# Gated linear attention beside a top-2 expert layer on one core: the experts' down-projection as three fp16 products in place of one fp32 product

## The chip, the cores and the metric

One core of one Trainium2 chip runs the whole program in one launch. Its engines are TensorE (matmuls, weight loads), VectorE, ScalarE and GpSimd, and SyncE starts most transfers. The metric is the device time of that core in microseconds. The trace names the engines PE (PEld for weight loads), DVE, ACT, POOL and SP.

## The reference

The input is 32 x 256 tokens of 128 numbers. Each is normalized, then goes two ways, and the two results are multiplied onto it. The attention way is a gated linear recurrence of 16 heads over 256 steps. The other way is a layer of eight experts of which each token takes its two best:

```python
logits = tokens @ router_w.T
topk_vals, topk_idx = jax.lax.top_k(logits, TOP_K)
weights = jax.nn.softmax(topk_vals, axis=-1)
h = jnp.einsum('td,edf->etf', tokens, w1)      # 128 -> 256, each expert
h = jax.nn.gelu(h, approximate=False)
out_all = jnp.einsum('etf,efd->etd', h, w2)    # 256 -> 128, the down-projection
output = jnp.sum(weights[:, :, None] * gathered, axis=1)
...
x = x + s * _silu(ffn(xn))                     # s: the attention's result
```

## The kernel before, in words

The 8192 tokens are 64 tiles of 128, four tiles to a block, 16 blocks. The program has four stretches.

First, tokens are loaded, normalized and routed, and GpSimd sends each token's row to a place in device memory that is set aside for its pair of experts (`send`, L394, 64 indirect transfers). All tokens that need the same two experts then lie together, in at most `SLOTS` = 91 units of up to 128 tokens.

Second, `step(k)` runs for k = 0 to 14, with eight places e = 0 to 7 in each. Every engine has its own list, written out by the same loops (TensorE L1169, ScalarE L553, VectorE L936, GpSimd L415), and the engines meet at semaphores only. `units(k, e, ahead)` says which unit an operation at a place belongs to: from step 3 on, place e of step k brings unit 8(k - 3) + e, and `ahead` shifts an operation to earlier or later places. A unit goes through these operations:

- the slot is loaded, turned on TensorE three places ahead (`turn_slots`, at odd places, two units at once), and split by VectorE into fp16 halves (`keep_slots`);
- `up` (L1122) multiplies by w1 in three fp16 products, high by high, high by low, low by high: 2 experts x 2 halves of the hidden width x 3 = 12 matmuls of 128 columns;
- `gelu` (L531) on ScalarE writes `h_act` in fp32;
- `down` (L1135), one place later, multiplies by w2 in fp32: 4 matmuls;
- `weigh_first` on ScalarE, `add_second` on VectorE weigh and add the two experts' results; for two units at a time `silu_tanh` and `silu_of` follow, and `send_back` on GpSimd scatters the rows to the buffer `mixed` in device memory, four places behind `up`.

The numbers of a unit's experts are read on TensorE's own queue by `read_experts` (L1118), one place ahead; the weights' columns are addressed by these registers. Between the units stand the attention's parts of block k and its neighbours: four projections a step (`project`, places 1, 2, 4, 5), `past_sums` and a state product at place 1, `states` at 1 to 4, `cross` at 3, `decay` at 5, `turn_go` at 2, the output projection `out_proj` (L1155, four fp32 matmuls) at 7. At place 6 ScalarE needs other functions: `exponentials` (L495) loads another table, works, and loads the first one again (L579).

Third, w1 is split into fp16 halves on the way: ScalarE copies the high half, VectorE subtracts (`split_w1`, L675). w2 is loaded into `w2_sb` and used as it is.

Last, the blocks of `mixed` are loaded into 14 landing places `back` (five of their own, the rest in tiles that are free by then, L151 to L155), gated on GpSimd or VectorE (`gate_back`), added to the tokens (`add_back`, L869) and stored. `load_back` (L273) reuses a place once the sum that read it is done.

Of the kernel before, what the change touches and what calls it, by code (L numbers as in the profile page):

```python
# [5 lines left out]
ALU = mybir.AluOpType  # L6
ACT = mybir.ActivationFunctionType
# [40 lines left out]
BACK = 5  # L48


def gla_moe_kernel(nc, x, Wq, Wk, Wg1, Wg2, Wv, Wg, bg, Wo, router_w, w1, w2, out):
# [9 lines left out]
    with ExitStack() as ctx:  # L61
# [24 lines left out]
        w2_sb = [sb(f"w2_sb{f}", [P, EXPERTS * P]) for f in range(FH)]  # L86
# [17 lines left out]
        gate_t = sb("gate_t", [P, TILES, P])  # L104


        with ExitStack() as early:
# [37 lines left out]
        h_act = [sb(f"h_act{i}", [P, 512]) for i in range(3)]  # L145
# [6 lines left out]
        late_home = [w2_sb[f][:, c * 512:(c + 1) * 512] for f in range(FH) for c in range(2)]  # L152
        late_home += [w[f][:, :].bitcast(F32) for w in (w1_hi, w1_lo) for f in range(FH)]
        late_home.append(h_act[2][:, :])
# [5 lines left out]
        x_loaded = [sem(f"x_loaded{b}") for b in range(blocks)]  # L160
        w_small, w1_loaded, w2_loaded, pad_stored = sem("w_small"), sem("w1_loaded"), sem("w2_loaded"), sem("pad_stored")
        consts, pad_made, tokens_made, w1_high, w1_split = (
            sem("consts"), sem("pad_made"), sem("tokens_made"), sem("w1_high"), sem("w1_split"))
# [26 lines left out]
        slot_turned, slot_high, slot_t_done, up_done, gelu_done, down_done = (  # L190
            sem("slot_turned"), sem("slot_high"), sem("slot_t_done"), sem("up_done"), sem("gelu_done"), sem("down_done"))
        ya_done, mix_done, mix_t_done, silu_done = sem("ya_done"), sem("mix_done"), sem("mix_t_done"), sem("silu_done")
        mixed_out = [sem(f"mixed_out{i}") for i in range(RING)]
        back_loaded = [sem(f"back_loaded{i}") for i in range(len(back))]
# [36 lines left out]
        def _(sp):  # L231
            def load_x(b):
                for c in range(2):
                    t = TILES * b + 2 * c
                    sp.dma_start(xs[:, t:t + 2, :], xb[b, c]).then_inc(x_loaded[b], 16)
# [10 lines left out]
            for f in range(FH):  # L246
                sp.dma_start(w2_sb[f][:, :].rearrange("p (e d) -> p e d", d=P),
                             w2[:, f * P:(f + 1) * P, :].rearrange("e p d -> p e d")).then_inc(w2_loaded, 16)
# [24 lines left out]
            def load_back(n):  # L273
                wait(sp, summed, n - len(back) + 1)
                sp.dma_start(back[n % len(back)], gb[ORDER[n]]).then_inc(back_loaded[n % len(back)], 16)
# [47 lines left out]
        def gate_back(eng, b, done):  # L323
            n = ORDER.index(b)
            eng.wait_ge(attn_done, b + 1)
            eng.wait_ge(back_loaded[n % len(back)], 16 * (n // len(back) + 1))
# [4 lines left out]
        def _(pool):  # L331
# [117 lines left out]
        def _(act):  # L449
# [81 lines left out]
            def gelu(u):  # L531
                wait(act, up_done, u + 1)
                wait(act, down_done, u - 2)
# [737 lines left out]
```

## Time and profile before

| | us |
|---|---|
| median of 3 runs (lowest, highest) | 530.62 (530.53, 532.39) |
| profiled execution | 529.62 |
| its span, first to last instruction | 527.7 |
| busy in the span: TensorE, VectorE, ScalarE, GpSimd | 396.2, 342.3, 274.1, 290.8 |

Time in the three runs is that of whole executions; the trace is one further execution, and all its times count from the start of its span. A line number such as L1140 belongs to the kernel before. A row's "idle before, releaser" tells what ended the engine's idle time; "issue" is time in which the engine waited for nothing that the profile shows. Matmuls overlap, so a busy TensorE is not one at its peak; an fp32 matmul whose operands are both data appears as two records.

### The profile page before, as it was taken

Reading aid. Unit: us, or ns where it says so; the run is one execution under the profiler, and the core shown is the slowest. Engines: PE = TensorE matmul, PEld = TensorE weight load, DVE = VectorE, ACT = ScalarE, POOL = GpSimd, SP = SyncE. Lnnn points to the kernel's source line nnn. Section 1 sums busy time; section 2 is a strip of 40 time slices with the busy share of each in tenths; the row PEclk is TensorE's granted clock in tenths of the full one; section 3 lists DMA queues with packets and bytes.
Section 4 is the critical chain, followed back from the end, with each engine's and each line's share of the span. In section 5 each row is a group of like instructions: output and inputs, shape, how many; then the busy total and the mean of one; then the engine's idle time right before and its main releaser. Section 6 shows DMA issues by size and latency. Waiting matters only on the chain.

```text
span 527.7 us, 11632 instructions
## 1 busy us (share of the span) xinstructions
PE 396.2 (75%) x3037; PEld 273.9 (52%) x3037; DVE 342.3 (65%) x806; ACT 274.1 (52%) x602; POOL 290.8 (55%) x320
## 2 busy tenths in 40 slices
PE   0434443787798998989898989999898989877532
PEld 0223321223466676757676676767576767644221
DVE  7878887745765656646574746566565747375995
ACT  0745534524648465565747474756556474734110
POOL 4443777877315537272736455463728274557791
PEclk9999999856999999999999999999999999998755
DMA  5835111332201111111011111111111110006427
GB/s 152 261 99 145 54 57 52 106 110 71 56 24 34 39 37 42 37 38 47 28 48 32 42 38 47 31 42 37 37 43 37 42 31 26 18 25 226 139 78 204
DMA packets 49852, 35.76 MB, mean 68 GB/s; under 512 B 6729, under 2 KB 45266, under 8 KB 49794
## 3 DMA queue, kind: packets, MB, share of 16 engines
q1 hardware_dynamic: 44834, 24.77, 16.9%
q0 software_dynamic: 4960, 10.27, 6.2%
q8 instruction: 31, 0.51, 0.4%
q14 instruction: 27, 0.22, 0.2%
HBM read 16.87 MB, written 18.14 MB: 66 GB/s over the span
## 4 chain that ended last, share of the span: by engine, by line
PE 52%; POOL 14%; issue 14%; DVE 9%; ACT 6%; SPq 2%; DMA 1%; ACTq 0%; DVEq 0%; POOLq 0%
PE y_ps L1140 15%; POOL slots L398 12%; PE state_ps L1071 9%; PE h_ps L1130 4%; PE h_ps L1132 3%; PE h_ps L1131 3%; PE turn_ps L1113 3%; ACT L496 2%; DVE xs L876 2%; PE misc_ps L1014 2%; PE misc_ps L1015 2%; PE misc_ps L1016 2%; DVE stats L646 2%; PE misc_ps L1079 2%; PE misc_ps L1050 1%
## 5 line engine op out<-in xcount | busy, mean ns | idle before, releaser
L412 POOL DMA_INDIRECT mixed<-silu,slot x91 | 89.4, 982 | 155.5 <-DVE silu L902 142.9
L1140 PE MATMUL y_ps<-w_sb,h_act 128*128 x728 | 101.5, 283 | 7.2 <-ACT h_act L534 7.2
L1140 PEld LDWEIGHTS y_ps<-w_sb,h_act 128*128 128x128 f32 x728 | 88.4, 192 | 10.5 <-issue 8.8
L892 DVE SCALAR_TENSOR_TENSOR mix<-y_ps,slot,ya 128x128 f32<-128x128 f32 x91 | 31.9, 351 | 86.3 <-ACT ya L539 86.3
L398 POOL DMA_INDIRECT slots<-row,place_u x64 | 66.2, 1034 | 27.7 <-issue 19.2
L534 ACT ACTIVATE h_act<-h_ps 128x512 f32<-128x512 f32 x91 | 54.4, 598 | 48.8 <-PE h_ps L1132 48.6
L1071 PE MATMUL state_ps<-kv,tri 128*128 128x512 f32 x120 | 70.2, 669 | 6.7 <-DVE qs L834 5.2
L473 ACT ACTIVATE proj<-misc_ps 128x448 f32<-128x448 f32 x64 | 34.6, 541 | 76.0 <-PE misc_ps L1050 74.5
L1130 PE MATMUL h_ps<-slot_t,w_hi 128*128 128x128 f16 x364 | 71.2, 221 | 3.7 <-issue 2.0
L1131 PE MATMUL h_ps<-slot_t,w_hi 128*128 128x128 f16 x364 | 70.6, 219 | 0.0
L1132 PE MATMUL h_ps<-slot_t,w_lo 128*128 128x128 f16 x364 | 70.6, 219 | 0.0
L298 POOL TENSOR_TENSOR kv<-k_dec,proj 128x512 f32<-128x512 f32 x56 | 63.5, 1141 | 1.3 <-PE h_ps L1071 0.6
L834 DVE TENSOR_TENSOR qs<-state_ps,q_dec 128x512 f32<-128x512 f32 x58 | 40.1, 691 | 22.3 <-PE state_ps L1071 15.9
L539 ACT ACTIVATE ya<-y_ps,slot 128x128 f32<-128x128 f32 x91 | 33.6, 369 | 26.8 <-PE y_ps L1140 26.8
L1130 PEld LDWEIGHTS h_ps<-slot_t,w_hi 128*128 x364 | 35.2, 97 | 14.6 <-issue 9.2
L842 DVE TENSOR_REDUCE o<-qs 128x128 f32<-128x512 f32 x60 | 41.2, 686 | 2.0
L1131 PEld LDWEIGHTS h_ps<-slot_t,w_hi 128*128 x364 | 35.5, 98 | 3.9 <-issue 3.6
L1132 PEld LDWEIGHTS h_ps<-slot_t,w_lo 128*128 x364 | 35.3, 97 | 0.3
L454 ACT ACTIVATE row<-xs,shift,rstd 128x128 f32<-128x128 f32 x64 | 26.1, 482 | 14.7 <-DVE shift L668 14.7
L883 DVE CAST slot_t<-turn_ps 128x256 f16<-128x256 f32 (+1 forms) x46 | 19.3, 420 | 16.5 <-PE h_ps L1132 15.6
L1071 PEld LDWEIGHTS state_ps<-kv,tri 128*128 128x128 f32 x120 | 21.5, 211 | 14.6 <-issue 12.5
L1113 PE MATMUL turn_ps<-ident,slot 128*128 128x128 f32 x91 | 19.7, 295 | 11.9 <-issue 10.8
(259 smaller groups left out, 788.9 us busy)
## 6 DMA issues: line engine op xcount, KB each, us to landing
slot<-slots SPq DMA_DIRECT2D x91, 65.5 KB, 1.8
xs<-in_L_attn_inputs_dram SPq DMA_DIRECT2D x32, 128.0 KB, 2.6
out_dram<-xs SPq DMA_DIRECT2D x32, 128.0 KB, 1.9
slots<-pad SPq DMA_DIRECT2D x55, 65.5 KB
back<-mixed SPq DMA_DIRECT2D x7, 256.0 KB, 3.0
mixed<-silu,slot POOLq DMA_INDIRECT x91, 2.3
w_raw<-in_L_ffn_w_dram SPq DMA_DIRECT2D x1, 1024.0 KB, 7.2
w_sb<-in_L_ffn_w_dram SPq DMA_DIRECT2D x2, 512.0 KB, 8.5
```

The costliest lines, as they stand in the source:

```text
L298: eng.tensor_tensor(kv[i][:, :].rearrange("p (h v k) -> p h v k", h=HEADS, v=DV), kk, vv, ALU.mult).then_inc(kv_done, 1)
L398: pool.indirect_dma_start(slots[:, :], bass.IndirectOffsetOnAxis(place_u[:, t:t + 1], 0), row[:, t, :], None).then_inc(sent[t // TILES], 16)
L412: pool.indirect_dma_start(mixed[:, :], bass.IndirectOffsetOnAxis(slot[u % RING][:, TOKEN:TOKEN + 1].bitcast(U32), 0), silu[u // 2 % SILU][ ...
L534: act.activation(h_act[u % 3][:, :], h_ps[u % 2][:, :], ACT.Gelu).then_inc(gelu_done, 1)
L834: dve.tensor_tensor(qs[i % 2][:, :].rearrange("p (h v k) -> p h v k", h=HEADS, v=DV), bank[:, :].rearrange("p (h v k) -> p h v k", h=HEADS ...
L842: dve.tensor_reduce(o_of(b)[:, i, :].rearrange("p (h v) -> p h v", h=HEADS), qs[i % 2][:, :].rearrange("p (h v k) -> p h v k", h=HEADS, v= ...
L1071: pe.matmul(bank[:, :], tri[:, :], kv[i][:, :], start=True, stop=True).then_inc(state_done, 1)
L1113: i = pe.transpose(turn_ps[:, u % 2 * P:(u % 2 + 1) * P], slot[u % RING][:, 0:P], ident[:, :])
L1130: pe.matmul(dst, w1_hi[f][:, w], xh, start=True, stop=False)
L1131: pe.matmul(dst, w1_hi[f][:, w], xl, start=False, stop=False)
L1132: m = pe.matmul(dst, w1_lo[f][:, w], xh, start=False, stop=True)
L1140: m = pe.matmul(y_ps[u % 2][:, i * P:(i + 1) * P], h_act[u % 3][:, (2 * i + f) * P:(2 * i + f + 1) * P], w2_sb[f][:, bass.ds(experts[u][i] ...
```

## The change

`w2` is loaded in four pieces into the four tiles `kv`, which the attention needs only later, and is split into `w2_hi` and `w2_lo` ahead of the units, by four copies of ScalarE and four subtractions of VectorE. `gelu` runs twice on the same input, once into `h_act` in fp32 and once into `h_hi` in fp16; VectorE's new `split_h` writes the rest, `h_lo`, in fp16. `down` makes three fp16 products of these, 12 matmuls in place of 4. It stands two places behind `up`, not one, and all that follows a unit is one place later too. Three landing places are lost at the end (11 in place of 14), and a block's loads share one semaphore.

```diff
-BACK = 5
+BACK = 3
...
+        w2_raw = kv
...
-        h_act = [sb(f"h_act{i}", [P, 512]) for i in range(3)]
+        h_act = [sb(f"h_act{i}", [P, 512]) for i in range(2)]
+        h_hi = [sb(f"h_hi{i}", [P, 512], F16) for i in range(3)]
+        h_lo = [sb(f"h_lo{i}", [P, 512], F16) for i in range(3)]
...
-                    u = units(k, e, -4)
+                    u = units(k, e, -5)
                     if u is not None:
                         send_back(u)
...
             def gelu(u):
                 wait(act, up_done, u + 1)
+                wait(act, h_split, u - 1)
                 wait(act, down_done, u - 2)
-                act.activation(h_act[u % 3][:, :], h_ps[u % 2][:, :], ACT.Gelu).then_inc(gelu_done, 1)
+                act.activation(h_act[u % 2][:, :], h_ps[u % 2][:, :], ACT.Gelu).then_inc(h_whole, 1)
+                act.activation(h_hi[u % 3][:, :], h_ps[u % 2][:, :], ACT.Gelu).then_inc(gelu_done, 1)
...
+            for f in range(FH):
+                for h in range(2):
+                    act.activation(w2_hi[f][:, h * 512:(h + 1) * 512], w2_raw[2 * f + h][:, :], ACT.Copy).then_inc(w2_high, 1)
...
+            def split_w2():
...
+                        dve.tensor_tensor(w2_lo[f][:, c], w2_raw[2 * f + h][:, :], w2_hi[f][:, c], ALU.subtract).then_inc(w2_split, 1)
...
+            def split_h(u):
+                wait(dve, h_whole, u + 1)
+                wait(dve, gelu_done, u + 1)
+                wait(dve, down_done, u - 2)
+                dve.tensor_tensor(h_lo[u % 3][:, :], h_act[u % 2][:, :], h_hi[u % 3][:, :], ALU.subtract).then_inc(h_split, 1)
...
                     if units(k, e, -1) is not None:
-                        add_second(units(k, e, -1))
-                    u = units(k, e, -3)
+                        split_h(units(k, e, -1))
+                    if units(k, e, -2) is not None:
+                        add_second(units(k, e, -2))
+                    u = units(k, e, -4)
...
             def down(u):
-                wait(pe, gelu_done, u + 1)
+                wait(pe, h_split, u + 1)
                 wait(pe, mix_done, u - 1)
                 for i in range(2):
+                    w = bass.ds(experts[u][i], P)
+                    dst = y_ps[u % 2][:, i * P:(i + 1) * P]
                     for f in range(FH):
-                        m = pe.matmul(y_ps[u % 2][:, i * P:(i + 1) * P], h_act[u % 3][:, (2 * i + f) * P:(2 * i + f + 1) * P],
-                                      w2_sb[f][:, bass.ds(experts[u][i], P)], start=(f == 0), stop=(f == FH - 1))
+                        c = slice((2 * i + f) * P, (2 * i + f + 1) * P)
+                        pe.matmul(dst, h_hi[u % 3][:, c], w2_hi[f][:, w], start=(f == 0), stop=False)
+                        pe.matmul(dst, h_hi[u % 3][:, c], w2_lo[f][:, w], start=False, stop=False)
+                        m = pe.matmul(dst, h_lo[u % 3][:, c], w2_hi[f][:, w], start=False, stop=(f == FH - 1))
                 m.then_inc(down_done, 1)
...
-                    if units(k, e, -1) is not None:
-                        down(units(k, e, -1))
+                    if units(k, e, -2) is not None:
+                        down(units(k, e, -2))
```

TensorE's list at one place of a step, from the down-projection to the reads of the expert table, in the kernel before. An ISA or REGISTER_ALU row computes an address; TENSOR_LOAD is a read of the table.

```order
L1140 ISA [waits mix_done,gelu_done]
L1140 MATMUL y_ps<-w_sb,h_act 128x128
L1140 REGISTER_ALU
L1140 MATMUL y_ps<-w_sb,h_act 128x128
L1140 ISA
L1140 MATMUL y_ps<-w_sb,h_act 128x128
L1140 REGISTER_ALU
L1140 MATMUL y_ps<-w_sb,h_act 128x128
L1119 TENSOR_LOAD expert_at
L1119 ISA x2
L1119 TENSOR_LOAD expert_at
L1119 ISA x2
```

The same place in the changed kernel, its first half: the two products of the first expert's halves. The second expert's repeat these ten rows without the wait.

```order
L1172 REGISTER_ALU [waits mix_done,h_split]
L1172 MATMUL y_ps<-w_hi,h_hi 128x128
L1173 REGISTER_ALU
L1173 MATMUL y_ps<-w_lo,h_hi 128x128
L1174 MATMUL y_ps<-w_hi,h_lo 128x128
L1172 REGISTER_ALU
L1172 MATMUL y_ps<-w_hi,h_hi 128x128
L1173 REGISTER_ALU
L1173 MATMUL y_ps<-w_lo,h_hi 128x128
L1174 MATMUL y_ps<-w_hi,h_lo 128x128
```

Four matmuls and four address rows became twelve and eight; the table reads behind them stay as they are.

ScalarE's list at two places of a step, in the kernel before.

```order
L534 ACTIVATE h_act<-h_ps 128x512 [waits down_done,up_done]
L539 ACTIVATE ya<-y_ps,slot 128x128 [waits mix_done,down_done]
L546 ACTIVATE mix_t<-mix 128x256 [waits silu_done,mix_done]
L551 ACTIVATE q_turned<-misc_ps 128x128 [waits crossed,past_summed]
L473 ACTIVATE proj<-misc_ps 128x448 [waits q_done,gate_done,log_g_done,kv_done,proj_done]
```

The same in the changed kernel.

```order
L542 ACTIVATE h_act<-h_ps 128x512 [waits down_done,h_split,up_done]
L543 ACTIVATE h_hi<-h_ps 128x512
L548 ACTIVATE ya<-y_ps,slot 128x128 [waits mix_done,down_done]
L560 ACTIVATE q_turned<-misc_ps 128x128 [waits crossed,past_summed]
L479 ACTIVATE proj<-misc_ps 128x448 [waits q_done,gate_done,log_g_done,kv_done,proj_done]
```

A second gelu stands behind the first, and the tanh of a pair of units has moved to the next place.

## Rows read from the trace of the kernel before

**Rows 1.** Busy time by stretch: start and end, length, then each engine's.
```profile
core 0: us, PE busy (x) PEld busy (x) DVE busy (x) ACT busy (x) POOL busy (x), PEclk, DMA share, GB/s
46.00:130.00 84.00, 50.32 (x296) 23.89 (x296) 60.50 (x180) 37.92 (x77) 64.98 (x63) 0.86 0.29 83
...
309.00:338.00 29.00, 26.45 (x228) 19.80 (x225) 17.37 (x38) 17.55 (x39) 14.93 (x15) 1.00 0.14 39
```
**Rows 2.** Chain of waits, one dense unit: start, us, what.
```profile
270.67 0.06 PE h_ps L1130
...
271.34 0.95 PE y_ps L1140 x8
272.28 0.12 issue
```
**Rows 3.** Groups of instructions, 120 to 490 us.
```profile
L1140 PE MATMUL y_ps<-w_sb,h_act 128*128 x728 | 101.5, 283 | 7.2 <-ACT h_act L534 7.2
...
L534 ACT ACTIVATE h_act<-h_ps 128x512 f32<-128x512 f32 x91 | 54.4, 598 | 48.8 <-PE h_ps L1132 48.6
...
L298 DVE TENSOR_TENSOR kv<-k_dec,proj 128x512 f32<-128x512 f32 x4 | 2.6, 685 | 0.0
```
**Rows 4.** TensorE's waits: total, times, longest.
```profile
PE turn_ps L1113 <- issue: 10.8, 22, 1.2
...
PE misc_ps L1097 <- issue: 7.7, 12, 0.7
...
PE y_ps L1140 <- ACT h_act L534: 7.2, 11, 0.9
```
**Rows 5.** Weight loads in order of time, one step: start, us, line, idle before.
```profile
308.82 0.10 PEld L1130 LDWEIGHTS h_ps<-slot_t,w_hi 128*128 x1
...
309.48 0.10 PEld L1130 LDWEIGHTS h_ps<-slot_t,w_hi 128*128 x1
309.73 0.97 PEld L1166 LDWEIGHTS misc_ps<-wo,go_t 128*128 128x128 f32 x8
...
312.00 0.10 PEld L1130 LDWEIGHTS h_ps<-slot_t,w_hi 128*128 x1 [0.41 <-issue]
...
316.87 0.97 PEld L1140 LDWEIGHTS y_ps<-w_sb,h_act 128*128 128x128 f32 x8
318.64 0.23 PEld L1097 LDWEIGHTS misc_ps<-proj,k_dec 128*64 128x64 f32 x4 [0.80 <-issue]
...
329.82 0.30 PEld L1071 LDWEIGHTS state_ps<-kv,tri 128*128 128x128 f32 x2 [0.26 <-issue]
...
337.26 0.20 PEld L1113 LDWEIGHTS turn_ps<-ident,slot 128*128 128x128 f32 x2 [0.39 <-issue]
```
**Rows 6.** TensorE in order of time, behind the first unit's up-projection.
```profile
141.38 0.22 PE L1132 MATMUL h_ps<-slot_t,w_lo 128*128 128x128 f16 x1
142.84 0.41 PE L1113 MATMUL turn_ps<-ident,slot 128*128 128x128 f32 x2 [1.25 <-issue]
```
**Rows 7.** ScalarE in order of time, around a pair of table loads.
```profile
138.26 1.28 ACT L496 ACT_TABLE_LOAD   x1
...
141.19 1.28 ACT L579 ACT_TABLE_LOAD   x1
...
142.98 0.59 ACT L534 ACTIVATE h_act<-h_ps 128x512 f32<-128x512 f32 x1
143.46 0.63 ACT L512 ACTIVATE gate_t<-proj 128x512 f32<-128x512 f32 x1
```
**Rows 8.** ScalarE and VectorE ahead of the units.
```profile
77.87 0.54 ACT L473 ACTIVATE proj<-misc_ps 128x448 f32<-128x448 f32 x1 [6.56 <-PE misc_ps L1050]
...
98.33 0.43 DVE L685 SCALAR_TENSOR_TENSOR kg_neg<-proj 128x256 f32<-128x256 f32 x1 [1.85 <-ACT proj L473]
```
**Rows 9.** VectorE and GpSimd in the tail.
```profile
505.25 2.74 DVE L876 TENSOR_TENSOR xs<-xs,back 128x512 f32<-128x512 f32 x2
...
510.68 1.63 POOL L327 TENSOR_TENSOR h_act<-h_act,row 128x512 f32<-128x512 f32 x1
```

More of the change, by code:

```diff
@@ L85, in gla_moe_kernel @@
         w1_lo = [sb(f"w1_lo{f}", [P, EXPERTS * P], F16) for f in range(FH)]
-        w2_sb = [sb(f"w2_sb{f}", [P, EXPERTS * P]) for f in range(FH)]
+        w2_hi = [sb(f"w2_hi{f}", [P, EXPERTS * P], F16) for f in range(FH)]
+        w2_lo = [sb(f"w2_lo{f}", [P, EXPERTS * P], F16) for f in range(FH)]
         wo = sb("wo", [P, P])
@@ L151, in gla_moe_kernel @@
         back = [sb(f"back{i}", [P, TILES, P])[:, :, :] for i in range(BACK)]
-        late_home = [w2_sb[f][:, c * 512:(c + 1) * 512] for f in range(FH) for c in range(2)]
-        late_home += [w[f][:, :].bitcast(F32) for w in (w1_hi, w1_lo) for f in range(FH)]
-        late_home.append(h_act[2][:, :])
+        late_home = [w[f][:, :].bitcast(F32) for w in (w2_hi, w2_lo, w1_hi, w1_lo) for f in range(FH)]
         back += [t.rearrange("p (j d) -> p j d", d=P) for t in late_home]
@@ L157, in gla_moe_kernel @@
         o2 = h_act[1][:, :].rearrange("p (t d) -> p t d", d=P)
-        x_loaded = [sem(f"x_loaded{b}") for b in range(blocks)]
+        block_in = [sem(f"block_in{b}") for b in range(blocks)]
         w_small, w1_loaded, w2_loaded, pad_stored = sem("w_small"), sem("w1_loaded"), sem("w2_loaded"), sem("pad_stored")
-        consts, pad_made, tokens_made, w1_high, w1_split = (
-            sem("consts"), sem("pad_made"), sem("tokens_made"), sem("w1_high"), sem("w1_split"))
+        consts, pad_made, tokens_made, w1_high, w1_split, w2_high, w2_split = (
+            sem("consts"), sem("pad_made"), sem("tokens_made"), sem("w1_high"), sem("w1_split"), sem("w2_high"),
+            sem("w2_split"))
         wprep, wprep_pe, split_done, bg_split = sem("wprep"), sem("wprep_pe"), sem("split_done"), sem("bg_split")
@@ L274, in load_back @@
                 wait(sp, summed, n - len(back) + 1)
[L275 removed]
+                sp.dma_start(back[n % len(back)], gb[ORDER[n]]).then_inc(block_in[ORDER[n]], 16)
             def store(n):
@@ L591, in _ @@
                                ACT.Copy).then_inc(w1_high, 1)
+            act.wait_ge(w2_loaded, 16 * 2 * FH)
+            for f in range(FH):
+                for h in range(2):
+                    act.activation(w2_hi[f][:, h * 512:(h + 1) * 512], w2_raw[2 * f + h][:, :], ACT.Copy).then_inc(w2_high, 1)
             for i in range(TILES):
@@ L679, in split_w1 @@
                                       w1_hi[f][:, :].rearrange("p (e n) -> p e n", n=P), ALU.subtract).then_inc(w1_split, 1)
+            def split_w2():
+                for f in range(FH):
+                    for h in range(2):
+                        c = slice(h * 512, (h + 1) * 512)
+                        dve.wait_ge(w2_high, 2 * f + h + 1)
+                        dve.tensor_tensor(w2_lo[f][:, c], w2_raw[2 * f + h][:, :], w2_hi[f][:, c], ALU.subtract).then_inc(w2_split, 1)
             def negative_abs(n):
@@ L1181, in step @@
                         out_proj(k - 2, misc_ps[1])
-                    if units(k, e, -1) is not None:
-                        down(units(k, e, -1))
+                    if units(k, e, -2) is not None:
+                        down(units(k, e, -2))
                     if units(k, e, 1) is not None:
```

23 lines of the change are left out of this document (12 added, 11 removed).

## The prediction

> **What bounds the kernel now.** I read the table of stretches first. From 46 to 130 us GpSimd sends rows (65.0 us of spans in 84 us) and TensorE is busy 50.3; from 138 to 470 us the 91 units run, and in a typical step of theirs TensorE is busy 26.4 of 29 us, VectorE 17.4, ScalarE 17.6, GpSimd 14.9, at a granted clock of 1.00, the 2.4 GHz level [rows 1]. The 58 us behind that are the tail. So the units decide, and TensorE in them. But "busy" hides two limits there, and I looked at both.
>
> The array. In the chain of waits a dense unit shows twelve fp16 matmuls of the up-projection from 270.67 to 271.34, 0.67 us, then eight fp32 passes of the down-projection in 0.95 us [rows 2]. Each of the down-projection's four matmuls is recorded as two: 728 = 91 x 8 [rows 3].
>
> The issue. In the table of waits TensorE's transposes of slots idle 10.8 us in 22 cases and the products of `past_sums` 7.7 us in 12 cases for "issue", nothing that another engine does; for ScalarE's gelu it idles 7.2 us in 11 cases [rows 4]. The weight loads in order of time show why. At 316.87 the down-projection starts, its passes are loaded in 0.97 us, and the next load comes only at 318.64, 1.77 us later [rows 5]: between them stand the two reads of the expert table (`read_experts`), for which the sequencer is held. The same pair takes 1.74 to 1.86 us in all eleven steps. At 329.82 and at 337.26 the loads wait for issue again [rows 5]. From 318.64 to 329.82 TensorE issued three units and their neighbours, from 329.82 to 337.26 two more. The places where it looks dense in between are thus not ahead of the sequencer by much: a lead won on the 512-column products is spent on the next table read. **I read the unit phase as paced by TensorE's instruction issue, with the array just hidden below it.**
>
> **The change part by part.**
>
> Fewer passes in the array, more instructions. Twelve fp16 matmuls replace eight fp32 passes. In the array that saves 0.95 - 0.67 = 0.28 us per unit, taking the up-projection's twelve of the same shape as their price [rows 2]. In the issue it adds four matmuls and four register instructions, as the order shows. Their price: at 308.82 an up-projection starts behind an issue wait and hands over to the next operation at 309.73, 0.91 us for twelve matmuls and seven register instructions (0.91 to 0.97 in eleven steps) [rows 5]. The output projection, four fp32 matmuls like the down-projection's, goes with a down-projection and its table reads from 309.73 to 312.00, 2.27 us; less the 1.77 us above, it costs 0.50 us itself [rows 5]. That is 0.50 / 8 = about 0.06 per recorded matmul with its waits, and leaves (0.91 - 12 x 0.0625) / 7 = 0.02 per register instruction. Four and four more: 4 x 0.0625 + 4 x 0.02 = 0.33 us per unit, an estimate.
>
> Bounds of that. The first unit has an up-projection and a table read but no down-projection: its last matmul starts at 141.38, the next instruction comes at 142.84, idle for issue 1.25 [rows 6]. At most 1.46 us are thus reads, so an old down-projection issues in at least 1.77 - 1.46 = 0.31; a new one in at most 0.94; the difference is at most 0.63 us. From below: an old one in at most 0.70 (0.50 and four register instructions at the 0.05 by which a group of three stands off), a new one in at least 0.84 (0.91 without the hand-over's waits): 0.14 us. I take 0.33, since the output projection has the same four matmuls. 91 units: 91 x 0.33 = +30 us, with ends 13 and 57.
>
> A rule on this. The four groups of three inside the issue-paced up-projection start from 308.82 to 309.48, a mean of 0.22 us apart, against 0.167 in the dense case [rows 2, 5]. The Trainium skill, "TensorE: Matmul & The Clock Gate", in "Part 2: What happens when you issue a matmul", has the sequencer spend about 62 ns on each MATMUL where it decodes in ucode, and names this the bound where array work is shorter. The row agrees, at 0.22 / 3 = 73 ns with register work in it. By the page alone, an estimate, four more MATMULs make 91 x 4 x 0.062 = 23 us instead of 30, and the sum below would be 547.
>
> Down-projection one place later. After the table loads of ScalarE the down-projection at place 0 waits for gelu, 7.2 us over the run [rows 4]. In the new order it takes the unit before, whose gelu was done ahead of the loads; the next one that must wait is the up-projection at place 1. The two loads and what lies between hold ScalarE from 138.26 to 142.47, 4.2 us [rows 7]. With 1.1 for a double gelu before and behind, 0.6 for its two small operations and 0.3 for the start, it has the next unit 7.3 us after the up-projection of place 6. The issue up to that waiting up-projection: an old down-projection is 0.50 + 4 x 0.02 = 0.58, so the reads are 1.77 - 0.58 = 1.19 and a new one 0.91. Place 6 has 2.1 of these left; place 7 has transposes 0.25, up 0.91, output projection 0.50 and 2.1 again; place 0 has 0.91 and 2.1; place 1 transposes 0.25: 9.1 us. ScalarE is back first, so the wait goes: -7.2 us. If it doesn't, nothing comes back here.
>
> Second gelu on ScalarE. Two such passes back to back start 0.48 us apart [rows 7]: 8 x 0.48 = 3.9 us per step on 17.6 busy of 29 [rows 1]. It has room; outside the stretch behind the table loads I cost it at 0.
>
> VectorE splits. `split_h` writes 128x512 from two SBUF operands; the nearest row of VectorE's is the 128x512 product at 685 ns [rows 3]. 8 x 0.65 = 5.2 us on 17.4 of 29 [rows 1]: 22.6, below the 31 us of a step that I expect. The split has a whole place for itself between gelu and the down-projection, and the old two-place ring of `y_ps` is kept. 0 us, cover 8 us per step.
>
> Splitting w2 ahead of the units. Four copies on ScalarE, four subtractions on VectorE. ScalarE idles 6.56 us ahead of the first projection copy at 77.87; VectorE 1.85 us ahead of L685 at 98.33 [rows 8]. The four subtractions (4 x 0.65 = 2.6) overrun the second gap by 0.8 us, while GpSimd's sends last until 130 [rows 1]. 0 us. Were the cover gone it would be 0.8.
>
> Three fewer landing places at the end: 11 loads at once, not 14, so blocks 11 to 15 are loaded once sums have freed a place. GpSimd takes block 13 at 510.68; its load would now wait for the third sum, in the pair of VectorE that starts at 505.25 [rows 9]: sum at 506.6, load some 3 us after, about 510.5. Just in time; block 14 and 15 are wanted later. The last unit also leaves a place later. Together +1 us, between 0 and 3.
>
> Sum: 30 - 7.2 + 1 = +24 on the profiled execution's 529.6 us, 553.4; the median of the runs stands 1.0 above that execution, so **554 us**.
>
> **The rivals.**
>
> Array sets the pace where TensorE shows no idle time (places 2 to 5, 45 units), issue only at 6, 7, 0, 1 (46 units): -45 x 0.28 + 46 x 0.33 - 7.2 = -4.6, 526 us, faster. For it: the chain of waits has array time end to end at those places, "issue" only 0.12 us [rows 2]. Against: the lead is nil again at 329.82 and 337.26, so these places issue no faster than the array works. It decides if at place 4 no issue wait is left. If the array decided in all 91 units, 91 x 0.28 + 7.2 = 33 less: 498.
>
> Issue and array cancel: the extra issue is at its lower end and the dense places absorb it. 46 x 0.14 - 7.2 = -0.8: 530 us. For it: the split between reads and matmuls rests on a subtraction. Against: the output projection's 0.50 repeats in every step.
>
> A new wait behind the table loads: ScalarE, with two gelus per unit, doesn't catch up, and TensorE's up-projection waits where the down-projection did. The 7.2 us stay, and three units per step come 0.48 us late: 3 x 0.48 x 11 = 15.8; 30 + 1 + 15.8: 577 us. For it: 48.6 us of gelu's idle time today show that ScalarE follows TensorE at once [rows 3]. Against: 9.1 us of issue in front of it. It decides if the up-projections show idle time for gelu of 1 us per step.
>
> **How the numbers follow.** Forecast 70%, new wait 14%, array 9%, cancelling 7%. The range of the forecast itself goes from +13 - 7 to +57 - 7: 536 to 581, the ends unlikely. 534 to 577 leaves out the two cases below and the upper part of the third, under 2 in 10. Half a percent, 2.7 us, is about what a measurement of this kernel can tell from no change: faster 0.09, same 0.07, slower 0.84.
>
> **What would show it.** A step of the units longer, 31 us instead of 28.8; TensorE's busy time down by 20 us or more while the span grows; idle time put down to "issue" at every place, ahead of states and projections too; the pair of down-projection and table reads 2.1 us from first to next load, not 1.77; no idle time of the down-projection for gelu. Wrong would be: dense chains with a 0.67 us down-projection and no issue between (the array paced it); idle for h_act or h_lo ahead of `y_ps` or `h_ps` (the new wait); a granted clock below 1.00 in the units, which none of this foresees.

## The result: 566 us, 6.5% slower

| | before | after |
|---|---|---|
| median of 4 runs (lowest, highest), us | 531.36 (530.53, 532.39) | 566.06 (564.62, 566.81) |
| profiled execution, and its span | 529.62, 527.7 | 565.63, 563.9 |
| ratio, 95% interval | | 1.0652 (1.0625, 1.068) |

The forecast was 554 in a range of 534 to 577. The direction and the mechanism it named held. One price in it was split wrongly, one edit that it put at nothing was not free, and the total came out 12 us too low.

In the profile after, the first part (busy time per engine) and the stretch of one step of units, to be set against [rows 1]:

```profile
PE 377.2 (67%) x3401; PEld 254.3 (45%) x3401; DVE 415.9 (74%) x901; ACT 315.7 (56%) x697; POOL 300.2 (53%) x320
```
```profile
264.59:296.25 31.66, 24.88 (x253) 17.83 (x253) 22.90 (x45) 20.64 (x46) 15.67 (x15) 1.00 0.13 35
```

TensorE has 19 us less to do than before (377.2 against 396.2), in a program that takes 36 us longer. Its clock is at 1.00 (2.4 GHz) in the step as before. No other engine is busy throughout either: VectorE, the fullest of the others, has 22.9 of 31.66 us. The waits of TensorE, sums over the run, to be set against [rows 4]:

```profile
PE turn_ps L1142 <- issue: 23.1, 21, 1.3
...
PE misc_ps L1126 <- issue: 13.7, 12, 1.2
...
PE state_ps L1100 <- issue: 9.9, 12, 0.9
...
PE h_ps L1159 <- issue: 9.2, 11, 0.9
...
PE state_ps L1100 <- POOL kv L304: 6.9, 10, 0.8
...
PE misc_ps L1135 <- issue: 6.0, 11, 0.6
...
PE h_ps L1159 <- ACT h_hi L543: 1.3, 1, 1.3
```

Before, nearly all of the idle time for issue stood at two lines [rows 4]; now it stands at every line that can follow the table reads. No down-projection waits for gelu or for its low half. One wait has grown from next to nothing (0.3 us before): that of the state products for GpSimd's `kv`. The pair of down-projection and table reads, as weight loads in order of time (start, us, line, idle before), the answer to 316.87 and 318.64 in [rows 5]:

```profile
304.68 0.10 PEld L1172 LDWEIGHTS y_ps<-w_hi,h_hi 128*128 128x128 f16 x1
304.79 0.10 PEld L1173 LDWEIGHTS y_ps<-w_lo,h_hi 128*128 128x128 f16 x1
304.82 0.10 PEld L1174 LDWEIGHTS y_ps<-w_hi,h_lo 128*128 128x128 f16 x1
304.90 0.10 PEld L1172 LDWEIGHTS y_ps<-w_hi,h_hi 128*128 128x128 f16 x1
305.01 0.10 PEld L1173 LDWEIGHTS y_ps<-w_lo,h_hi 128*128 128x128 f16 x1
...
306.89 0.23 PEld L1126 LDWEIGHTS misc_ps<-proj,k_dec 128*64 128x64 f32 x4 [1.29 <-issue]
```

From first load to next load this is 2.21 us, against 1.77 before (median of eleven steps 2.23, 2.21 to 2.34). That is 0.46 longer, though the down-projection now has less to do in the array.

The rows also show what the 0.46 is made of. In TensorE's list an address instruction stands ahead of every L1172 and every L1173 matmul, and none ahead of L1174. The loads of L1172 and L1173 start 0.11 us apart (304.68, 304.79, 304.90, 305.01), whether an L1174 lies in between or not. So each address instruction with its matmul takes 0.11 us of the issue, and the third matmul takes none that shows. Four address instructions more make 0.45 of the 0.46 us.

Where the 36.2 us of span are: ScalarE's table loads mark the steps (one of them stands at 138.26 in [rows 7]).

```profile
141.84 1.28 ACT L502 ACT_TABLE_LOAD   x1
...
486.39 1.28 ACT L502 ACT_TABLE_LOAD   x1
```

The first is 3.6 us later. From the first to the twelfth it is 344.55 us, before 314.19 (138.26 to 452.45): 30.4 more. The stretch from the thirteenth to the end grew by 2.0 (50.5 to 52.5), and the step between by 0.3.

### The profile page after: what moved, and what is told of

It reads as the page before. It is cut to its first block, busy times and chain, and to the rows that moved or that the text cites. A ratio compares the mean times of both kernels' runs of the same rounds, so it can differ in the third digit from the quotient of the medians.

```text
span 563.9 us, 13008 instructions
## 1 busy us (share of the span) xinstructions
PE 377.2 (67%) x3401; PEld 254.3 (45%) x3401; DVE 415.9 (74%) x901; ACT 315.7 (56%) x697; POOL 300.2 (53%) x320
## 4 chain that ended last, share of the span: by engine, by line
POOL 39%; issue 29%; PE 17%; DVE 13%; SPq 1%; DMA 1%; POOLq 0%; DVEq 0%
POOL slots L404 12%; POOL mixed L418 11%; POOL kv L304 8%; PE state_ps L1100 5%; POOL go L327 2%; POOL q_dec L321 2%; DVE xs L896 2%; POOL k_dec L311 2%; DVE stats L659 2%; DVE qs L854 1%; PE misc_ps L1135 1%; PE h_ps L1159 1%; POOL rstd L398 1%; DVE gate L878 1%; PE y_ps L1173 1%
## 5 line engine op out<-in xcount | busy, mean ns | idle before, releaser
L418 POOL DMA_INDIRECT mixed<-silu,slot x91 | 95.4, 1048 | 154.3 <-DVE silu L928 141.7
L404 POOL DMA_INDIRECT slots<-row,place_u x64 | 68.8, 1075 | 27.7 <-issue 19.2
L1100 PE MATMUL state_ps<-kv,tri 128*128 128x512 f32 x120 | 68.3, 653 | 21.1 <-issue 9.9
L912 DVE TENSOR_TENSOR h_lo<-h_act,h_hi 128x512 f16<-128x512 f32 x91 | 75.8, 833 | 0.0
L1172 PE MATMUL y_ps<-w_hi,h_hi 128*128 x364 | 68.8, 218 | 0.4
L1174 PE MATMUL y_ps<-w_hi,h_lo 128*128 x364 | 68.9, 219 | 0.0
L1173 PE MATMUL y_ps<-w_lo,h_hi 128*128 x364 | 68.9, 218 | 0.0
L304 POOL TENSOR_TENSOR kv<-k_dec,proj 128x512 f32<-128x512 f32 x56 | 61.2, 1099 | 0.7
L543 ACT ACTIVATE h_hi<-h_ps 128x512 f16<-128x512 f32 x91 | 54.2, 596 | 0.0
L1172 PEld LDWEIGHTS y_ps<-w_hi,h_hi 128*128 128x128 f16 x364 | 35.4, 97 | 3.9 <-issue 1.1
```

The costliest lines, as they stand in the source:

```text
L304: eng.tensor_tensor(kv[i][:, :].rearrange("p (h v k) -> p h v k", h=HEADS, v=DV), kk, vv, ALU.mult).then_inc(kv_done, 1)
L404: pool.indirect_dma_start(slots[:, :], bass.IndirectOffsetOnAxis(place_u[:, t:t + 1], 0), row[:, t, :], None).then_inc(sent[t // TILES], 16)
L418: pool.indirect_dma_start(mixed[:, :], bass.IndirectOffsetOnAxis(slot[u % RING][:, TOKEN:TOKEN + 1].bitcast(U32), 0), silu[u // 2 % SILU][ ...
L912: dve.tensor_tensor(h_lo[u % 3][:, :], h_act[u % 2][:, :], h_hi[u % 3][:, :], ALU.subtract).then_inc(h_split, 1)
L1100: pe.matmul(bank[:, :], tri[:, :], kv[i][:, :], start=True, stop=True).then_inc(state_done, 1)
L1172: pe.matmul(dst, h_hi[u % 3][:, c], w2_hi[f][:, w], start=(f == 0), stop=False)
```

## The experiments

The theory: the units are paced by the issue of TensorE's instructions, held by the table reads; the longer list of the down-projection lengthens the issue. Rivals: the array sets the pace; the load on ScalarE and VectorE (a second gelu, a split per unit) does. All medians below are to be set against the kernel before in the same session, 530.6 to 531.3 us.

**The reads made cheap, in the changed kernel.** First the table is read once in all:

```diff
-                experts[u] = [pe.value_load(expert_at[0:1, i * P + u:i * P + u + 1], min_val=0, max_val=P * (EXPERTS - 1)) ...]
+                if not experts:
+                    experts[0] = [pe.value_load(...) ...]
+                experts[u] = experts[0]
```

> The changed kernel with the expert table read once, for the first unit; all others use that unit's two registers, so the matmuls keep their addresses in registers and their number (the experts chosen are then not the reference's). Theory, the issue of TensorE's instructions paces the units and the reads hold it: each unit gives back about 1.2 us (1.19 to 1.28), 91 x 1.2 = 109 us if nothing else stands just below; the step falls from 31.65 us to 22, but VectorE (22.7 us busy per step) and ScalarE (20.8) then stand beside it, so a step of 23 to 26 us and 566 - 12 x 7 = about 480 us (470 to 505). Rival, the array or the other engines set the pace in most places and the reads lie beside their work: at most the 1.2 us at places 6, 7, 0 and 1 of a step go, and what bounds them takes over: 545 to 566 us.

Then one read per unit, for both registers:

```diff
+                _, experts[u] = nc.values_load_multi_w_load_instructions(
+                    expert_at[0:1, :].rearrange("a (i p) -> a i p", p=P)[:, 0:2, u], [mybir.EngineType.PE], min_val=0,
+                    max_val=P * (EXPERTS - 1), skip_runtime_bounds_check_because="the table is made of multiples of 128 below 1024")
```

> The changed kernel with one read of the expert table per unit in place of two: one instruction fills both registers, and the four bound instructions behind the reads are gone. All else, and what is computed, as before. Theory, issue paces the units: the hold of 1.28 us per unit falls to about half, 0.6, so 91 x 0.65 = 59 us less, about 507 us (490 to 530); the pair of down-projection and reads falls from 2.21 to about 1.55 us. If the price is that of a register and not of an instruction: nothing saved on the reads themselves, only on the four bound instructions at some 0.02 to 0.05 each: 548 to 560. Rival, array or other engines pace: 560 to 566.

Measured: 529.46 and 530.46 us. Both give back the whole loss, and neither reaches the 480 or 507 expected. The first edit did more than its text says: with the same two registers for all units the addresses did not change either, and the program has 1980 instructions less (11028 against 13008), 22 for each of 90 units. Six of these are the reads, the other 16 the address instructions. The second edit is the cleaner one: it takes away 5 instructions per unit, one read and four that check bounds, and leaves the addresses. With one read the pair falls from 2.21 to 1.55:

```profile
286.68 0.10 PEld L1173 LDWEIGHTS y_ps<-w_hi,h_hi 128*128 128x128 f16 x1 [1.15 <-issue]
...
288.23 0.23 PEld L1126 LDWEIGHTS misc_ps<-proj,k_dec 128*64 128x64 f32 x4 [0.63 <-issue]
```

So issue did pace the units. The traces' records of TensorE's sequencer divide the gain: of the changed kernel's two reads each takes 0.36 us for the load and 0.29 for the two instructions on its bounds, 1.29 in all, and the one load that fills both registers takes 0.59 (medians). Of the 0.71 us saved, 0.57 are the bound instructions and 0.14 the second load.

What stopped the gain is the next limit: behind ScalarE's table loads TensorE waits for the other engines, in the kernel with the table read once (the first two lines) and with one read per unit (the third), and then its clock drops for a while (last line, one stretch of the second kernel: 0.54 on average, between the 2.4 and the 1.2 GHz level).

```profile
PE h_ps L1161 <- ACT h_hi L543: 26.8, 11, 2.7
PE y_ps L1174 <- DVE h_lo L912: 13.2, 11, 1.3
```
```profile
PE y_ps L1173 <- DVE h_lo L912: 11.0, 11, 1.1
```
```profile
230.84:233.84 3.00, 2.87 (x8) 1.16 (x9) 2.68 (x5) 0.61 (x3) 2.81 (x4) 0.54 0.12 28
```

**One read per unit, in the kernel before** (the same edit).

> The kernel before with one read of the expert table per unit in place of two, the four bound instructions behind them gone, nothing else changed. Theory, issue paces these units too but the array, with its fp32 passes, stands just below: the pair of down-projection and reads falls from 1.77 to about 1.1 us, and the gain is cut off by the array and by the wait for gelu at place 0: 15 to 45 us less, about 500 us. If a read costs by the register: 515 to 525. Rival, array pace in both kernels: 527 to 531, no change.

Measured: 514.54 us, ratio 0.969 (0.9674, 0.9707). Issue paced the kernel before as well. Its pair is now 1.09 us with no idle time; of the 91 down-projections none is followed by idle time for issue over 0.3 us any more, where it was 47 of 91:

```profile
279.75 0.97 PEld L1141 LDWEIGHTS y_ps<-w_sb,h_act 128*128 128x128 f32 x8
280.84 0.20 PEld L1097 LDWEIGHTS misc_ps<-proj,k_dec 128*64 128x64 f32 x4
```

The gain is cut off by the wait for gelu at place 0, which grew from 7.2 to 20.9 us.

**Two products in place of three.**

```diff
-                        pe.matmul(dst, h_hi[u % 3][:, c], w2_lo[f][:, w], start=False, stop=False)
-                        m = pe.matmul(dst, h_lo[u % 3][:, c], w2_hi[f][:, w], start=False, stop=(f == FH - 1))
+                        m = pe.matmul(dst, h_hi[u % 3][:, c], w2_lo[f][:, w], start=False, stop=(f == FH - 1))
```

> The changed kernel with two products in the down-projection, 8 matmuls in place of 12: the product of the low half of h with the high half of w2 is left out. The second gelu, the split on VectorE and all waits stay, as do the register instructions (8 per unit). Theory, issue paces: 91 x 4 x 0.0625 = 23 us less, 543 us; at the 0.46 us per unit by which the pair of down-projection and reads grew (against 0.33 forecast), spread over eight more instructions, 91 x 4 x 0.06 to 0.11 = 21 to 40 us less, 526 to 545. Rival, the load on ScalarE, VectorE and GpSimd (second gelu, splits) makes the longer units and the matmuls nothing: 562 to 566.

Measured: 575.31 us, slower than with three products, which no theory had. One step of it in stretches:

```profile
207.50:210.50 3.00, 2.04 (x20) 1.57 (x20) 0.78 (x4) 2.99 (x6) 1.66 (x2) 0.94 0.01 3
210.50:213.50 3.00, 2.28 (x20) 2.25 (x21) 1.65 (x4) 2.08 (x6) 2.73 (x3) 0.50 0.07 22
213.50:216.50 3.00, 2.21 (x11) 1.19 (x10) 2.07 (x6) 1.32 (x4) 2.81 (x3) 0.50 0.19 50
216.50:219.50 3.00, 3.00 (x13) 1.18 (x12) 2.05 (x5) 0.52 (x1) 2.64 (x4) 0.50 0.17 44
...
204.18:237.50 33.32, 26.53 (x222) 18.36 (x223) 21.39 (x46) 20.59 (x46) 15.72 (x15) 0.85 0.13 33
```

For some 9 us of this step the clock is at 0.50, the 1.2 GHz level, right behind a stretch in which TensorE was busy 2.04 of 3.00 us. Five of the ten full steps of the units are as long (33.3 to 33.4 us, at a mean clock of 0.85 to 0.90). With less work between the same reads the kernel lost its clock, and with it more than the four matmuls could give. At 1.00 the pairs hardly differ: where `cross` follows, 1.38 us with two and with three products, where a projection follows 1.35 and 1.36, where transposes follow 1.85 and 1.95. So the four matmuls are not what makes the pair long, which agrees with the rows of the changed kernel above.

**The third product cut to one column.**

```diff
-                        m = pe.matmul(dst, h_lo[u % 3][:, c], w2_hi[f][:, w], start=False, stop=(f == FH - 1))
+                        m = pe.matmul(y_ps[u % 2][:, i * P:i * P + 1], h_lo[u % 3][:, c], w2_hi[f][:, bass.ds(experts[u][i], 1)],
+                                      start=False, stop=(f == FH - 1))
```

> The changed kernel with the third product of the down-projection cut to its first column: as many matmuls, register instructions and reads as in the changed kernel (566 us), less work in the array (the other columns lack the low half of h). Theory, issue paces and nothing else moves: 566 us, the pair of down-projection and reads 2.2 us. Theory with the clock, from the kernel with two products (575 us, a granted clock of 0.85 over a step where the changed kernel has 1.00): with less work in the array the clock falls here too, 572 to 590. Rival, the array paces: 545 to 560.

Measured: 578.49 us, the theory with the clock. A step that kept its clock, and one that didn't:

```profile
202.67:234.41 31.74, 23.89 (x254) 17.31 (x255) 22.70 (x46) 20.65 (x47) 15.71 (x15) 1.00 0.14 36
399.53:433.08 33.55, 26.92 (x253) 19.19 (x253) 21.40 (x46) 20.59 (x46) 15.80 (x15) 0.85 0.12 34
```

At full clock the step is 31.74 us, as in the changed kernel (31.66), though a third of the down-projection's columns are gone. The array does not set the pace. Seven of the ten steps are of the longer kind, some 1.7 us each, which makes the 12 us. This fall of the clock was forecast, from the run with two products.

**One place later, alone**, in the kernel before: four edits like

```diff
-                    if units(k, e, -1) is not None:
-                        down(units(k, e, -1))
+                    if units(k, e, -2) is not None:
+                        down(units(k, e, -2))
```

> The kernel before with one part of the change alone: the down-projection and all that follows a unit stand one place later (four edits of a place number); fp32 product, one gelu and two reads stay. Theory, as forecast: the 7.2 us that the down-projection waits for gelu at place 0 go, the last unit is a place later (+1): 531.0 - 6 = 525 us (522 to 527), and no wait for gelu appears elsewhere. Rival, TensorE's issue takes the time back, since the sequencer runs no further ahead than before: 530 to 532, the 7.2 us turning up as idle for issue. Rival two, the up-projection now waits where the down-projection did: 528 to 533.

Measured: 523.45 us, ratio 0.9866 (0.9851, 0.9881), 7.1 us less than before in its session (530.57). No wait for gelu is left among TensorE's waits. The tail is 2.3 us longer than before (52.8 from the thirteenth table load to the end), as it is in the changed kernel (2.0), so that part of the change's tail belongs to the place and not to the lost landing places.

**No second gelu, no split of h.**

```diff
-                act.activation(h_act[u % 2][:, :], h_ps[u % 2][:, :], ACT.Gelu).then_inc(h_whole, 1)
...
-                        m = pe.matmul(dst, h_lo[u % 3][:, c], w2_hi[f][:, w], start=False, stop=(f == FH - 1))
+                        m = pe.matmul(dst, h_hi[u % 3][:, c], w2_hi[f][:, w], start=False, stop=(f == FH - 1))
...
-                        split_h(units(k, e, -1))
```

> The changed kernel without the second gelu and without the split of h on VectorE: the third product takes the high half of h again in place of the low one, so TensorE's 12 matmuls, its register instructions and its reads are the same; ScalarE has 91 activations less and VectorE 91 subtractions (75.8 us of its busy time). Theory, issue paces: the units stay as they are, but for the 6.9 us that the state products wait for GpSimd, which VectorE's splits delay: 559 to 566 us. Rival, the load on ScalarE and VectorE makes the longer units: 535 to 550.

Measured: 566.46 us, nothing. The state products no longer appear with a wait for `kv`; they wait for issue instead, 17.1 us in place of 9.9 and 6.9:

```profile
PE turn_ps L1138 <- issue: 23.9, 21, 1.3
PE state_ps L1096 <- issue: 17.1, 22, 1.0
```

The rival with the load of ScalarE and VectorE falls, and the new wait for `kv` cost nothing.

**The split of w2 taken off VectorE.**

```diff
-            split_w2()
...
+                    act.activation(w2_lo[f][:, h * 512:(h + 1) * 512], w2_raw[2 * f + h][:, :], ACT.Copy).then_inc(w2_split, 1)
```

> The changed kernel with the four subtractions that split w2 taken off VectorE: the low halves are written by four more ScalarE copies of w2 instead (the low half then holds w2 again, not the rest). Theory, the 3.6 us by which the unit phase starts later come from these subtractions, which stand beside GpSimd's sends (one send took 6.33 us while they ran, 2.99 at that place before): the first table load of the units moves from 141.84 to 138.3 to 139 us and the total falls by 3 to 3.6: 562.5 us. Rival, the later start comes from the load of w2 in four pieces or from w1's split: no change, 566, first table load at 141.8.

Measured: 562.22 us, ratio 1.0594 (1.0579, 1.0608): 3.1 us less by the ratios, 3.8 by the medians. In the changed kernel VectorE and GpSimd stood like this:

```profile
94.00 2.34 DVE L691 TENSOR_TENSOR w_lo<-w_raw,w_hi 128x1024 f16<-128x1024 f32 x2
96.27 2.48 DVE L699 TENSOR_TENSOR w_lo<-kv,w_hi 128x512 f16<-128x512 f32 x4
...
94.20 6.33 POOL L404 DMA_INDIRECT slots<-row,place_u  x1 [0.30 <-issue]
100.83 1.36 POOL L404 DMA_INDIRECT slots<-row,place_u  x1 [0.30 <-issue]
```

Behind the subtractions VectorE went on without a gap:

```profile
98.68 0.41 DVE L705 SCALAR_TENSOR_TENSOR kg_neg<-proj 128x256 f32<-128x256 f32 x1
99.02 0.67 DVE L878 SCALAR_TENSOR_TENSOR gate<-gate_t,proj 128x512 f32<-128x512 f32 x1
100.00 0.43 DVE L311 TENSOR_TENSOR k_dec<-proj,e_neg 128x256 f32<-128x256 f32 x1 [0.31 <-ACT span_dec L488]
```

In the edited kernel only the split of w1 stands beside that send, and VectorE is idle behind it:

```profile
94.12 2.34 DVE L692 TENSOR_TENSOR w_lo<-w_raw,w_hi 128x1024 f16<-128x1024 f32 x2
...
94.31 2.98 POOL L404 DMA_INDIRECT slots<-row,place_u  x1 [0.30 <-issue]
97.60 0.96 POOL L404 DMA_INDIRECT slots<-row,place_u  x1 [0.30 <-issue]
```

A send of 0.96 us lasted as long as VectorE ran one instruction behind the other. It ended 0.84 us after the last of them in the changed kernel (99.69 to 100.53) and 0.83 after the last in the edited one (96.46 to 97.29). The last of the 64 sends starts at 133.23 in the changed kernel and at 130.49 in the edited one, and the first table load of the units moves from 141.84 to 138.31, where it was in the kernel before (138.26). The Trainium skill, "SBUF — State Buffer", "SBUF: two separate sides", says that VectorE with two SBUF inputs and a GpSimd instruction that reads SBUF exclude each other for whole instructions. The rows agree, and even across several instructions: the send did not get in between them.

**What an instruction costs in the issue.** To the kernel before, one place later, four fp16 matmuls of one column are added ahead of each down-projection, first with a constant address, then with one from the expert's register:

```diff
+                for i in range(4):
+                    pe.matmul(y_ps[u % 2][:, 2 * P:2 * P + 1], wall_hi[:, 0:P], wall_lo[:, 0:1], start=True, stop=True)
```
```diff
+                for i in range(2):
+                    for f in range(FH):
+                        pe.matmul(y_ps[u % 2][:, 2 * P:2 * P + 1], wall_hi[:, 0:P], w1_lo[f][:, bass.ds(experts[u][i], 1)], start=True, stop=True)
```

> The kernel before with the down-projection one place later (523.5 us) and four further fp16 matmuls of a single column ahead of each down-projection, into a column that nothing reads, without register instructions or waits of their own. Theory, TensorE's issue paces and counts instructions: the four cost what the third product cost between the kernels with two and three of them, 2.23 - 1.885 = 0.345 us in the pair of down-projection and reads, so that pair goes from 1.77 to 2.1 us; at all 91 units that is 31 us, less where the array hides it: 535 to 555. Rival, the array paces: a one-column matmul is next to nothing there, 523 to 530 and the pair at 1.77.

> The kernel before with the down-projection one place later and four one-column matmuls ahead of each down-projection, as in the run that made 533.1 us, but each with an address of its own, from the expert's register: four register instructions per unit more, in matmuls and array work the same. Theory, the register instructions carry the price at 0.11 us each: 533 + 91 x 0.46 = 575 us at most, less where the array hides it: 555 to 575, the pair of down-projection and reads from 1.92 to 2.3 us. Rival, a register instruction costs 0.02: 533 to 541, the pair at 1.92 to 2.0.

The 0.345 us in the first of these texts compared pairs at two different clocks, and was wrong. Measured: 533.13 and 561.88 us. The loads of one pair, first kernel, then second:

```profile
316.90 0.18 PEld L1139 LDWEIGHTS y_ps<-wall_lo,wall_hi 128*128 128x128 f16 x4
317.04 0.97 PEld L1142 LDWEIGHTS y_ps<-w_sb,h_act 128*128 128x128 f32 x8
318.80 0.23 PEld L1097 LDWEIGHTS misc_ps<-proj,k_dec 128*64 128x64 f32 x4 [0.80 <-issue]
```
```profile
301.72 0.43 PEld L1140 LDWEIGHTS y_ps<-w_lo,wall_hi 128*128 128x128 f16 x4
302.21 0.97 PEld L1143 LDWEIGHTS y_ps<-w_sb,h_act 128*128 128x128 f32 x8
303.94 0.23 PEld L1097 LDWEIGHTS misc_ps<-proj,k_dec 128*64 128x64 f32 x4 [0.76 <-issue]
```

Four bare matmuls: +9.7 us (533.13 - 523.45), 0.11 per unit; the pair goes from 1.77 to 1.92 (medians). Four address instructions more: +28.75 us, 0.32 per unit, 0.079 us each; the pair goes to 2.23, that of the changed kernel. These prices are means over all places, those included where the issue isn't the limit, and the runs are of different sessions, between which the kernel before moved by 0.7 us.

The records of TensorE's sequencer give the price in the issue alone. From the wait ahead of a down-projection to the first read behind it (medians) they have 0.57 us in the kernel one place later, 0.63 with the four bare matmuls, 1.05 with the four address instructions on top, 1.04 in the changed kernel and 1.03 in that with two products. So a bare matmul is 0.01 to 0.02 us of the issue and an address instruction some 0.1. The 0.15 by which the pair grew with the bare matmuls lies mostly in its start: its first load no longer comes behind an address instruction.

The kernel with the four address instructions computes the old fp32 product, and its pairs are those of the changed kernel at five of six kinds of places (2.23, 1.95, 1.79, 1.38, 1.38 against 2.23, 1.95, 1.79, 1.38, 1.36), and nearly so ahead of the state products (1.46 against 1.61), where both also wait for `kv`. Its steps are as long too (31.4 to 31.6 us). It has the same count of address instructions, 8 per unit, and of matmul records, 3401.

The test from the other side, constant addresses of w2 in the changed kernel:

```diff
-                    w = bass.ds(experts[u][i], P)
                     dst = y_ps[u % 2][:, i * P:(i + 1) * P]
+                    w = slice(i * P, (i + 1) * P)
```

> The changed kernel with constant addresses of w2 in the down-projection (the two halves of each unit take the weights of experts 0 and 1): 12 matmuls per unit as in the changed kernel, but none of its 8 register instructions; the reads stay, the up-projection uses them. Theory, the register instructions carry the price (at full clock the pair of down-projection and reads is as long with 8 matmuls or with a third product of one column as with 12, so the four matmuls are not it): 4 of them make the 0.46 us, so all 8 give back 0.9 us per unit, the pair falls from 2.23 to 1.3 us, and the total by some 35 us, to where the changed kernel with cheap reads ended, 530 us (515 to 540). Rival, as in the forecast, the matmuls carry it at 0.06 and a register instruction costs 0.02: 91 x 8 x 0.02 = 15 us less, 551 (547 to 556), pair 2.07.

Measured: 537.47 us, 28.6 less than the changed kernel, against 15 for the rival. That is 0.04 us for each of the eight address instructions, and no more than a lower bound, as other waits now stand in place of the issue. The pair is 1.46 to 1.51 at the same place, 0.75 shorter, but this isn't the price of eight instructions: in each of the eleven steps the down-projection here stands behind a wait for its low half (10.7 us over the run), as the first row shows:

```profile
293.78 0.10 PEld L1172 LDWEIGHTS y_ps<-w_hi,h_hi 128*128 128x128 f16 x1 [1.13 <-DVE h_lo L912]
...
295.24 0.32 PEld L1126 LDWEIGHTS misc_ps<-proj,k_dec 128*64 128x64 f32 x4 [0.27 <-issue]
```

**A version that beats both**: the kernel before, fp32 product, one read per unit and one place later.

> The kernel before with one read of the expert table per unit and the down-projection one place later. One read alone gave 514.5 us and left 20.9 us of waiting of the down-projection for gelu at place 0. Theory, that wait is a matter of the place: it goes, 514.5 - 20.9 + 1 = 495 us (492 to 500), TensorE's array paces all places. Rival, behind the table loads ScalarE is late for any order once the reads are short, as in the changed kernel with the table read once (26.8 us of up-projections waiting for gelu): 505 to 516, with the granted clock at 0.5 for some us of each step behind the wait.

Measured: 497.06 us, ratio 0.9371 (0.9354, 0.9387). Its step, and the longest wait of TensorE in the units:

```profile
266.73:292.62 25.89, 24.86 (x224) 19.09 (x222) 17.38 (x38) 17.02 (x38) 14.94 (x15) 1.00 0.16 43
```
```profile
PE h_ps L1131 <- ACT h_act L534: 11.9, 11, 1.4
```

TensorE is busy 24.9 of 25.9 us at full clock, and no row of its waits names issue any more. Of the wait behind the table loads 9 of 20.9 us went with the place; 11.9 are left, now ahead of the up-projections, and stand against ScalarE. So the theory was right in its number and only in part in its reason: the total fell by 17.5 us, and some 5 of the rest go with the clock. With one read alone five of ten full steps stood at a granted clock of 0.94 and took 27.83 us in place of 26.7 to 26.9; here all ten stand at 1.00.

## Why the prediction was right, and where not

The sum, as the runs have it: place -7.1, issue +38.4 (the run with four matmuls and four address instructions more, over the run one place later), w2 split +3.1 to 3.8. That is +34.4 to 35.1; measured were +34.7. Forecast were +24, 11 less: the issue was put 8 us too low and the split 3 to 4, and the place with its tail gave 1 more than thought. The result lies within the range because the issue's bounds, 0.14 to 0.63 us per unit, were wide enough for both.

- **Issue paces the units, the array is hidden.** Right. The array's saving of 0.28 us per unit bought nothing; a third product of one column left the full-clock step as it was.
- **Issue term, 0.33 us per unit, +30.** The mechanism was right, the size low: 38.4 / 91 = 0.42. The step that failed is the division of the 0.91 us of an up-projection [rows 5] into 0.0625 per matmul and 0.02 per register instruction. It is nearly the reverse. Over the whole kernel a register instruction cost 0.079 us and a bare matmul 0.03 (9.7 us / 91 / 4). In the issue alone the sequencer's records have some 0.1 and 0.01 to 0.02, and the rows at 304.68 to 305.01 agree, with 0.11 for the two together. Four times 0.11 in 91 units would be 40 us; 38.4 came. The output projection, from which the 0.0625 came, has fp32 matmuls and no registers, and its 0.50 us were taken as all issue.
- **The rule on decoding.** The up-projection's 73 ns per matmul, which I read as agreeing with the 62 ns that the Trainium skill gives, for a sequencer that decodes in ucode, in "TensorE: Matmul & The Clock Gate", "Part 2: What happens when you issue a matmul", held two address instructions per group of three. The bare matmul measured here costs less than 62 ns (27 by the total time, 10 to 20 by the sequencer's records), and the measurement decides for this kernel: the agreement was one of numbers only.
- **One place later, -7.2.** Right: the wait is gone. Alone the edit gave -7.1 with the longer tail already in it, for which the forecast was -7.2 + 1.
- **Second gelu 0, split of h 0.** Right, though the split takes 833 ns and not 650: without both the time is the same.
- **Splitting w2, 0.** Wrong, by 3.1 to 3.8 us. I compared the subtractions with VectorE's own gap [rows 8] and named GpSimd's sends as the cover, and did not ask what they do to the cover. The trace of the kernel before would have shown it: the one send beside the split of w1 took 2.99 us where its neighbours take 0.96.
- **Tail +1.** It was +2.0, and it comes with the place.
- **Rivals.** The array at places 2 to 5, and cancelling: out, as idle time for issue stands at every place. The new wait behind the table loads did not come in the changed kernel. It came as soon as the reads were cheap: 26.8 us of the up-projections with the table read once, and with one read per unit 11.0 of the down-projections, for the low half, and 2.9 of the up-projections.
- **Signs.** Step, pair, waits for issue at every place and the clock came as named. TensorE's busy time fell by 19.0 us, just short of the 20 or more.

Open: why the clock fell in the kernels with two products and with a one-column product, but not in the changed kernel. Ahead of the fall the kernel with two products was busy 2.04 of 3.00 us and then 2.28, at half the clock; the changed kernel, in stretches at the same place of two of its steps, 2.07 and then 2.17, or 2.25 and then 2.14, all at full clock. Nor is it told apart where the four bare matmuls cost most of their 9.7 us, as in the issue they are 0.06 per unit.

## What to carry to other kernels

Where a matmul's address comes from a register, count the address instructions and the table reads, with the instructions that check their bounds, in TensorE's list, and not the columns: a product split in three saves array time that an issue-bound stretch cannot use. Before costing an operation at nothing because something longer covers it, ask whether it slows the cover. And try the sequencer first: one read for two registers, without its bound instructions, and one place of slack gave 33.5 us, which no arithmetic in the array did.

## What the runs showed of the hardware

- An instruction that computes an address for a matmul, together with that matmul, takes 0.11 us of TensorE's issue (304.68 to 304.79 in the changed kernel), more than the 0.056 us (0.67 / 12) at which 128-column matmuls follow each other in the array [rows 2]. A second matmul behind the same address took no issue time that shows (304.79 to 304.90 is 0.11 too). Over the whole kernel four more address instructions per unit cost 0.079 us each (28.75 us / 364).
- Two table reads with their bound instructions hold the sequencer 1.29 us, one load of both registers 0.59; the four bound instructions alone are 0.57 of it.
- Less work in the array can cost time: with two of three products the granted clock fell to 0.50 for up to some 9 of 33 us in its longer steps, five of ten, and the kernel took 9 us more.
- One GpSimd send of 0.96 us took 6.33 beside eight VectorE instructions that ran back to back, six of them subtractions of two SBUF operands, and ended 0.84 us after the last of them.
